# Gated network of a transformer layer: chunks of 512 tokens in a loop, or chunks of 1024 tokens with operations of 1024 columns, unrolled

**Trace summary.** One profiled execution on the slowest core, in us unless ns is written; L12 is line 12 of the kernel. 1 busy time (PEld: TensorE's weight loads), 2 busy tenths in 40 slices (PEclk: granted clock), 3 DMA queues, 4 the chain that ended last, 5 costly groups with the idle time before them and its releaser, 6 DMA issues. The chain is left out here.

```text
span 1841.0 us, 22699 instructions
## 1 busy us (share of the span) xinstructions
PE 1651.9 (90%) x6342; PEld 849.7 (46%) x6342; DVE 1327.5 (72%) x1653; ACT 1106.2 (60%) x1555; POOL 1147.4 (62%) x710
## 2 busy tenths in 40 slices
PE   2999989999989998989998998749999999999995
PEld 1433333333333333433333332227766666667663
DVE  6268775676685566775566777428899998998996
ACT  2257664445674454765445765217878778778774
POOL 0037664564655554655555568508898898988985
PEclk8999999999999999999999998779999999999997
DMA  8201010023120023210012110164120211201101
GB/s 292 80 23 36 18 58 18 18 86 98 35 64 24 19 64 98 58 64 7 12 52 87 41 35 12 47 214 202 47 92 11 80 46 51 85 23 68 46 11 57
DMA packets 82400, 114.11 MB, mean 62 GB/s; under 512 B 11778, under 2 KB 45066, under 8 KB 81418
## 3 DMA queue, kind: packets, MB, share of 16 engines
q1 hardware_dynamic: 82314, 113.07, 18.3%
HBM read 70.59 MB, written 42.33 MB: 61 GB/s over the span
## 5 line engine op out<-in xcount | busy, mean ns | idle before, releaser
L591 POOL TENSOR_TENSOR part_sum<-part_sum,probs 128x1024 f32<-128x1024 f32 x192 | 453.9, 2364 | 241.8 <-ACT probs L700 229.0
L696 ACT ACTIVATE probs<-score_psum 128x1024 f32<-128x1024 f32 x256 | 249.3, 1023 | 272.1 <-PE score_psum L1046 269.1
L1495 PE MATMUL ffn_psum<-x_parts,w 128*128 (+1 forms) x1408 | 361.0, 401 | 34.7 <-DMA x_parts<-x_parts_scratch 14.3
L825 DVE TENSOR_TENSOR probs<-probs,max_psum 128x1024 f32<-128x1024 f32 x256 | 299.1, 1209 | 59.6 <-PE max_psum L1064 49.0
L1316 POOL TENSOR_TENSOR gate_up_sum<-part 128x512 f32<-128x512 f32 x176 | 269.3, 1532 | 96.4 <-DVE part L1436 95.6
L1495 PEld LDWEIGHTS ffn_psum<-x_parts,w 128*128 128x128 f32 x1408 | 257.8, 189 | 124.3 <-DVE part L1436 25.7
L814 DVE TENSOR_TENSOR run_max<-score_psum,run_max 128x1024 f32<-128x1024 f32 x192 | 234.6, 1222 | 97.9 <-ACT probs L696 90.7
L700 ACT ACTIVATE probs<-probs 128x1024 f32<-128x1024 f32 x256 | 262.1, 1060 | 57.4 <-DVE probs L825 54.1
L1046 PE MATMUL score_psum<-qT,kT 64*128 64x512 f32 x1024 | 266.2, 636 | 31.1 <-DVE run_max L814 27.8
L1436 DVE SCALAR_TENSOR_TENSOR part<-ffn_psum,consts,part 128x512 f32<-128x512 f32 x352 | 248.0, 740 | 52.0 <-ACT part L1351 25.8
L1002 PE MATMUL general_psum<-probs,v 128*64 128x512 f32 x1024 | 239.0, 609 | 14.0 <-DVE x_out L858 8.1
(11 more groups left out here) (98 smaller groups left out, 1767.8 us busy)
## 6 DMA issues: line engine op xcount, KB each, us to landing
x_parts_scratch<-x_parts SPq DMA_DIRECT2D x64, 256.0 KB, 2.8
x_parts<-x_parts_scratch SPq DMA_DIRECT2D x7, 2048.0 KB, 7.8
x_in<-in_L_attn_x_dram SPq DMA_DIRECT2D x48, 256.0 KB, 2.7
ffn_values<-stage SPq DMA_DIRECT2D x33, 256.0 KB, 3.5
w<-ffn_values SPq DMA_DIRECT2D x11, 768.0 KB, 14.5
residual<-in_L_attn_x_dram SPq DMA_DIRECT2D x32, 256.0 KB, 3.3
x_scratch<-x_out SPq DMA_DIRECT2D x32, 256.0 KB, 2.6
residual<-x_scratch SPq DMA_DIRECT2D x8, 1024.0 KB, 5.3
```

The lines of the kernel that those rows point to most:

```text
L591: nc.gpsimd.tensor_tensor(part_sum[:], part_sum[:], probs[:, c % 2, t], ALU.add).then_inc(part_sum_step, 1)
L696: nc.scalar.activation(probs[:, c % 2, t], score_psum[:, g % 2], ACT.Copy).then_inc(raw_done, 1)
L825: nc.vector.tensor_tensor(probs[:, c % 2, t], probs[:, c % 2, t], max_psum[:], ALU.add).then_inc(add_done, 1)
L1495: last = nc.tensor.matmul(psum[:, bank, :], w[:, i, which * KT + k, :], x_part(ph.chunk_of(use), part, k), start=part == 0, stop=part == 1)
```

**Starting point.**

| | before |
|---|---|
| time, median of 3 runs | 1847.82 us (1847.46 to 1850.72) |
| profiled execution | 1843.07 us, span 1841.0 us |
| PE, DVE, ACT, POOL busy over the span | 90%, 72%, 60%, 62% |
| first matmul of the network | 1235.12 us, after PE had been idle 14.04 us for x_parts |
| 1500 to 1600 us: PE, DVE, ACT, POOL busy | 93.32, 93.96, 75.75, 89.39 us |
| same stretch: matmuls, granted clock | 382, 1.00 |
| 1800 to 1841 us: PE, DVE, ACT, POOL busy; granted clock | 20.09, 24.73, 19.70, 22.82 us; 0.77 |
| 16 matmuls of L1495 back to back, at 1806.28 us | 3.91 us |
| ACT, 128x512: L1351, L1368, silu, h_high (mean) | 704, 676, 633, 641 ns |
| ACT, 128x1024, L696 in attention (mean) | 1023 ns |
| POOL, 128x512: L1316, L1327 (mean) | 1536, 1512 ns |
| chain of waits, 1400 to 1700 us, longest in total | ACT for DVE h 43.9 us; POOL for DVE part 40.7 us |
| loads of x_parts, 2048 KB each | 7.8 us to landing |

**Reference program.**

```python
x = x + attention(layernorm(x), Wq, bq, Wk, bk, Wv, bv, Wo, bo)   # x: (4, 1024, 512) f32, 8 heads
# the gated network; the weights are 4-bit codes with one scale for each group of 128 inputs
I = 1408
gate_up = einsum('bsh,oh->bso', layernorm(x), w_gu)               # w_gu: (2816, 512)
gate, up = gate_up[..., :I], gate_up[..., I:]
h = silu(gate) * up
y = einsum('bsi,hi->bsh', h, w_down)                              # w_down: (512, 1408)
rms = sqrt(mean(y * y, axis=-1, keepdims=True) + 1e-6)
x = x + y / rms
```

**Modification.** Chunks have 1024 tokens (one batch entry), so there are 44 tiles in place of 88, each of twice the columns. PSUM is used as 4 slots of two banks in place of 8 of one bank; ACT, DVE and POOL work on 1024 columns in one instruction, while PE still issues 512 columns at a time, 4 matmuls to a use. The order of a tile's products is gate 0, 1, up 0, 1, gate 2, 3, up 2, 3; POOL adds the gate's sums at use 5 and up's at use 7. Silu, h and the sums are written in place, and there are two buffers of each in place of three. The product h of tile n-1 stands behind use 1 of tile n on DVE, the rest h_low behind use 7. Outputs are copied two token tiles at once, the mean and power are done for two token tiles at a time, and the loop is gone: all 44 tiles are unrolled. x is loaded by group of inputs (1024 KB each, 6 slots).

```diff
+TILES_F = BATCH * FI
+LAG_F = 2
+Y_PAIRS = ST // 2
+
+
+SQUARE_AT = ((3, 0), (3, 1), (3, 3), (3, 5), (3, 7), (4, 1), (4, 3), (4, 5))
+EPS_AT = ((3, 4), (4, 0), (4, 2), (4, 7))
+RMS_AT = ((3, 5), (4, 1), (4, 4), (5, 0))
+FINISH_AT = ((4, 1), (4, 5), (5, 1), (5, 3), (5, 5), (6, 1), (6, 3), (6, 5))
...
 def ffn_uses():
 
 
-    gate_up = lambda i: [("gate_up", i, n) for n in range(2 * GROUPS)]
-    down = lambda i: [("down", i, j) for j in range(KT)]
-    back = [("y", r) for r in range(CT)]
-    start = down(0) + [u for i in range(3, AHEAD) for u in gate_up(i) + down(i - 2)]
-    start = start[:-KT]
-    shared = down(LATE_DOWN) + [u for i in range(AHEAD, FI) for u in gate_up(i) + down(i - 2)]
-    first = gate_up(0) + gate_up(1) + gate_up(2) + start
-    body = shared + gate_up(0) + down(FI - 2) + gate_up(1) + down(FI - 1) + gate_up(2) + back + start
-    last = shared + down(FI - 2) + down(FI - 1) + back
-    return first, body, last
+    uses = []
+    for n in range(TILES_F + LAG_F):
+        if n < TILES_F:
+            uses += [("gate_up", n, m) for m in range(2 * GROUPS)]
+        if n >= LAG_F:
+            done = n - LAG_F
+            if done % FI == 0 and done:
+                uses += [("y", done // FI - 1, q) for q in range(Y_PAIRS)]
+            uses += [("down", done, j) for j in range(KT)]
+    return uses + [("y", BATCH - 1, q) for q in range(Y_PAIRS)]
 
 
...
-    BANKS = 8
-    first_uses, body_uses, last_uses = ffn_uses()
-    first, body, last_ring = Ring(first_uses, BANKS), Ring(body_uses, BANKS), Ring(last_uses, BANKS)
-    BODIES = CHUNKS - 1
-    SLOTS = 3
+    SLOTS = 4
+    uses = ffn_uses()
+    ring = Ring(uses, SLOTS)
+    X_SLOTS = 6
+    DOWN_SLOTS = 3
     out_tiles = out.rearrange("b (t p) f -> (b t) p f", p=P)
+
+    WHICH = (0, 0, 1, 1, 0, 0, 1, 1)
+    GROUP = (0, 1, 0, 1, 2, 3, 2, 3)
...
-        residual = sb("residual2", [P, CT, F])
-        x_parts = sb("x_parts", [P, 2, 2, KT, NC], f32r)
-
-
-        part = sb("part", [P, SLOTS, 4, NC])
-        gate_up_sum = sb("gate_up_sum", [P, SLOTS, 2, NC])
-        silu = sb("silu", [P, SLOTS, NC])
-        h = sb("h", [P, SLOTS, NC])
-        h_high = sb("h_high", [P, SLOTS, NC], f32r)
-        h_low = sb("h_low", [P, SLOTS, NC], f32r)
-        down_part = sb("down_part", [P, SLOTS, KT // 2, NC])
-        yT = sb("yT", [P, KT, NC])
-        y = sb("y", [P, CT, F])
+        x_parts = sb("x_parts", [P, X_SLOTS, 2, SEQ], f32r)
+
+
+        gate_a = sb("gate_a", [P, 2, SEQ])
+        gate_b = sb("gate_b", [P, 2, SEQ])
+        up_a = sb("up_a", [P, 2, SEQ])
+        up_b = sb("up_b", [P, 2, SEQ])
+        h_high = sb("h_high", [P, 2, SEQ], f32r)
+        h_low = sb("h_low", [P, 2, SEQ], f32r)
+        down_part = sb("down_part", [P, DOWN_SLOTS, SEQ])
+        yT = sb("yT", [P, KT, SEQ])
+        y = sb("y", [P, ST, F])
+        residual = sb("residual2", [P, 4, F])
...
+        def part_of(n, m):
+            if WHICH[m]:
+                return up_a[:, n % 2] if m < 4 else up_b[:, n % 2]
+            return (gate_a if m < 4 else gate_b)[:, n % 2]
+
+        def flat(slot):
+            return psum[:, slot].rearrange("p a t -> p (a t)")
...
+            def load_x(c, k):
+                use = c * KT + k
+                s = use % X_SLOTS
+                if use >= X_SLOTS:
+
+                    before = use - X_SLOTS
+                    last = ("gate_up", before // KT * FI + FI - 1, (2, 3, 6, 7)[before % KT])
+                    sp.wait_ge(products_done, done(last))
+                sp.dma_start(x_parts[:, s].bitcast(f32), x_parts_scratch[c][:, :, k, :]).then_inc(x_loaded[s], 16)
...
        @block.gpsimd
+            for use in uses:
+                if use[0] == "gate_up":
+                    _, n, m = use
+                    if m == 5:
+                        wait_emptied(pool, use)
+                        nc.gpsimd.tensor_tensor(gate_a[:, n % 2], gate_a[:, n % 2], gate_b[:, n % 2], ALU.add
+                                                ).then_inc(gate_sum_ready, 1)
+                    if m == 7:
+                        wait_emptied(pool, use)
+                        nc.gpsimd.tensor_tensor(up_a[:, n % 2], up_a[:, n % 2], up_b[:, n % 2], ALU.add
+                                                ).then_inc(up_sum_ready, 1)
+                    if n // FI and (n % FI, m) in RMS_AT:
+                        inverse_rms(n // FI - 1, 2 * RMS_AT.index((n % FI, m)))
+                if use[0] == "down":
+                    _, n, j = use
+                    if on_gpsimd(j) and n % FI:
+                        wait_emptied(pool, use)
+                        if n % FI > 1:
+                            pool.wait_ge(y_added, added(n - 1, j))
+                        nc.gpsimd.tensor_tensor(yT[:, j, :], yT[:, j, :], down_part[:, added(n, j) % DOWN_SLOTS],
+                                                ALU.add).then_inc(y_added, 1)
+            for q in range(Y_PAIRS):
+                inverse_rms(BATCH - 1, 2 * q)
...
        @block.scalar
+            for use in uses:
+                bank = ring.bank[use]
+                if use[0] == "gate_up":
+                    _, n, m = use
+                    if m % 2 == 0:
+
+                        if m == 0 and n >= 2:
+                            act.wait_ge(h_ready, n - 2 + 1)
+                        if m == 2 and n >= 2:
+                            act.wait_ge(h_low_ready, n - 2 + 1)
+                        if m == 4 and n >= 2:
+                            act.wait_ge(gate_sum_ready, n - 2 + 1)
+                        if m == 6 and n >= 2:
+                            act.wait_ge(up_sum_ready, n - 2 + 1)
+                        act.wait_ge(products_done, done(use))
+                        nc.scalar.activation(part_of(n, m), flat(bank), ACT.Copy,
+                                             scale=group_scale(n, m)).then_inc(emptied[bank], 1)
+                    if m == 4 and n:
+                        round_h(n - 1)
+                    if m == 7 and n < LAG_F:
+                        silu(n)
+                    if n // FI and (n % FI, m) in SQUARE_AT:
+                        square_y(n // FI - 1, SQUARE_AT.index((n % FI, m)))
+                if use[0] == "down":
+                    _, n, j = use
+                    if on_gpsimd(j):
+                        act.wait_ge(products_done, done(use))
+                        if n % FI == 0:
+                            target = yT[:, j, :]
+                        else:
+                            number = added(n, j)
+                            target = down_part[:, number % DOWN_SLOTS]
+                            if number > DOWN_SLOTS:
+                                act.wait_ge(y_added, number - DOWN_SLOTS)
+                        nc.scalar.activation(target, flat(bank), ACT.Copy, scale=consts_of["down"](n % FI, j)
+                                             ).then_inc(emptied[bank], 1)
+                    if j == 1 and n + LAG_F < TILES_F:
+                        silu(n + LAG_F)
+                    if n == TILES_F - 2 and j == KT - 1:
+                        round_h(TILES_F - 1)
+                if use[0] == "y":
+                    copy_y(use[1], use[2])
+                    if use[1] == BATCH - 1:
+                        square_y(use[1], 2 * use[2])
+                        square_y(use[1], 2 * use[2] + 1)
...
        @block.vector
+            def multiply_h(n):
+                dve.wait_ge(silu_ready, n + 1)
+                dve.wait_ge(up_sum_ready, n + 1)
+                nc.vector.tensor_tensor(up_a[:, n % 2], gate_a[:, n % 2], up_a[:, n % 2], ALU.mult
+                                        ).then_inc(h_ready, 1)
+
+            def low_h(n):
+                dve.wait_ge(h_high_ready, n + 1)
+                if n >= 2:
+                    dve.wait_ge(products_done, done(("down", n - 2, KT - 1)))
+                nc.vector.tensor_tensor(h_low[:, n % 2], up_a[:, n % 2], h_high[:, n % 2].bitcast(f32), ALU.subtract
                                         ).then_inc(h_low_ready, 1)
...
+            for use in uses:
+                bank = ring.bank[use]
+                if use[0] == "gate_up":
+                    _, n, m = use
+                    if m % 2:
+
+                        wait_emptied(dve, ("gate_up", n, m - 1))
+                        dve.wait_ge(products_done, done(use))
+                        nc.vector.scalar_tensor_tensor(part_of(n, m), flat(bank), group_scale(n, m), part_of(n, m),
+                                                       ALU.mult, ALU.add).then_inc(emptied[bank], 1)
+                    if m == 1 and n:
+                        multiply_h(n - 1)
+                    if m == 7 and n:
+                        low_h(n - 1)
+                    if n // FI:
+                        c, at = n // FI - 1, (n % FI, m)
+                        if at in EPS_AT:
+                            add_eps(c, 2 * EPS_AT.index(at))
+                        if at in FINISH_AT:
```

(137 more changed lines are left out.)

253 lines of the change are left out of this document (22 added, 231 removed).

**Effect.** New time over old: 1.0301, so slower.

The change makes the kernel slower: 1904.66 us (median of 4 runs, 1901.81 to 1904.74) against 1847.75 us, ratio 1.0301 with a 95% interval of 1.0283 to 1.0318. The profiled execution has a span of 1902.9 us against 1841.0 us. The forecast was 1838 us, range 1788 to 1882 us.

The account below looks back on a forecast made before the run. DVE was taken to bound the gated network: 0.4 us saved per 1024-token tile, times 44, about 18 us, less about 4 for first loads and 5 for the tail, net about 10 us faster, 1838 us, range 1788 to 1882.

Parts of the forecast that it names:

- The price of an eviction: DVE in the gated network: an eviction of 1024 columns takes 1.27 us, six replacing twelve of 740 ns.
- a floor well below the pace of before: PE in the gated network: 48 matmuls of a 1024-token tile need about 11.5 us with transposes, against 13.2 us before.
- The forecast saving: Gated network: pace falls to 12.8 us per 1024 tokens, 0.4 us saved, times 44, about 18 us.
- the size of h and h_low: DVE in each 1024-token tile: the two operations take 1.65 us each, waits for POOL's additions included.
- the idle time of DVE: DVE in each 1024-token tile: idle time of four coarse slots brings 12.2 us of work to a 12.8 us pace.
- my worst case: Each tile: both h and h_low fall into a running POOL addition and take 2.2 us or more each.
- the four coarse slots: Gated network's PSUM slots: their idle time takes the tile from DVE's 12.2 us to a pace of 12.8 us.
- the forecast 12.2: DVE's time per 1024-token tile, with evictions, h and h_low at 1.65 us each and 1.3 us for finish operations.
- the strongest way to the other side: Each tile: h and h_low both meet a running addition, 2.2 us or more each; pace 13.6 us, about 1875 us.
- the larger first loads of x: Start of the gated network: loading x in larger first pieces costs about 4 us.

**Why the prediction was wrong.**

**The main cause of the outcome.** The changed kernel is 57 us slower mainly because the change moved two DVE operations, the product h and its rest h_low, forward in DVE's in-order queue. In the kernel before, h stands behind the eviction of use 3 and h_low behind the down evictions. In the changed kernel they stand behind use 1 and use 7, right ahead of evictions whose two-bank PSUM slots PE needs next, and there each waits for one of POOL's additions of 1024 columns: h takes 2.74 us in the mean, h_low 2.11, where 1.22 is what they need. PE then stood idle for 88.8 us of 500 in front of its gate and up products, against 17.3 before. With nothing but these two operations put back to their old places the changed kernel took 1865.9 us in place of 1904.7, and the time from its first to its last gate or up product fell from 620.7 to 579.5 us, with 574.7 in the kernel before. That is 41 of 46 us of this stretch. What the new places would cost in the kernel before, with eight slots and 512 columns, no run shows; so the share of the order alone and the share of the order together with coarse slots are not separated. The buffers, two in place of three, are not the cause: the changed kernel's list of waits from 1300 to 1800 us has none in which ACT, DVE or POOL waits for a buffer to be free.

**The rest is the tail.** Behind the last gate or up product the changed kernel takes 42.1 us, the one before 31.2: one tile's down products, additions, transposes and finish are for 1024 tokens in place of 512. In the changed kernel POOL's last two additions take 4.66 us (2.48 before), and from the first transpose to the end there are 17.0 us against 13.0. I read this off the two traces and made no run for it alone; it did not go away in any variant with full additions (40.7 to 45.0 us). Nor do the additions explain it: with all of them cut to 8 columns the tail is 35.4 us in the changed kernel and 25.8 in the one before, still 10 us apart.

```profile
1881.08 4.66 POOL L1281 TENSOR_TENSOR yT<-yT,down_part 128x1024 f32<-128x1024 f32 x2 [2.91 <-ACT down_part L1349]
...
1885.88 5.35 PE L1468 MATMUL ffn_psum<-ident,yT 128*128 128x128 f32 x32 [3.90 <-POOL yT L1281]
```

**The price of an eviction: right.** I had put an eviction of 1024 columns at 1.27 us, and 1.27 to 1.28 was measured; POOL's additions were put at 2.36 us, and 2.42 (yT) and 2.49 (gate) were measured, but 3.30 for up, which meets h_low. That PE has a floor well below the pace of before was right too, but it is 10.9 us for 1024 tokens, not 11.5 (three times the 3.91 us for 16 matmuls, from which I had worked it out, are even 11.7): with h_low out of the way and POOL's additions cut to 8 columns the tiles came every 10.9 us. The forecast saving, 0.4 us in each 1024-token tile, did not come: with h and h_low in their old places the stretch of the products still took 4.8 us more than in the kernel before.

**The step that failed: the size of h and h_low, and the idle time of DVE.** I had said that an operation of DVE on two SBUF tensors that begins within one of POOL's ends only after it, and that additions of 2.4 us can double this wait. That was right. I then sized h and h_low at 1.65 us each, about half-way between free (1.22) and the 2.2 us of my worst case, and gave 0.6 us of idle time to the four coarse slots; the places of the two operations in the queue had no term at all. They took 2.74 and 2.11 us, 1.55 us more per tile. Over 44 tiles this is 68 us, about the whole miss of 67, but that agreement is partly luck, for other terms moved as well. By the stretch from 1300 to 1800 us DVE was busy for 12.5 us in a mean tile of 14.1, near the forecast 12.2, since the finish operations, with those of the mean, took 0.9 us and not 1.3 and successive DVE records overlap by 0.5 us. Its idle time was 1.6 us and not 0.6, most of it the wait for ACT's first eviction of a tile that PE had begun late.

The error was to take the wait as a thing of chance. The order is fixed and each plain tile is like the last: use 5's eviction releases POOL's addition of the gate, use 7's eviction follows on DVE, and h_low begins 1.3 us into that addition; h begins right behind use 1, 0.3 us into the second of POOL's down additions. I had named this very case as the strongest way to the other side, with 2.2 us each, a pace of 13.6 us and 1875 us. By my own terms two operations of 2.2 us give 13.9 us (12.8 and twice 0.55) and about 1888 us, above the end of my range; the sum was wrong there. The pace was 14.0 in the plain tiles, as h met nearly a whole addition (3.15 us).

The Trainium skill, "SBUF — State Buffer", section "Who interferes with whom", says that VectorE and GpSimd share one pair of ports and that this pair is "an exclusive lock". The traces agree: h begins 2.06 us before the end of an addition and ends 1.09 us behind it, and with POOL's additions made as two of 512 columns, at the same number of columns, h fell from 2.74 to 2.00 us.

**Four coarse slots are not "some idle time".** I had added 0.6 us per tile for them, independent of the wait. I now read the two as bound together: a slot is held for as long as what stands ahead of its eviction, and with four slots in flight, each worth about 0.9 us of PE (10.9 us for 12 uses), a blocked operation of 2 to 3 us reaches PE at once. In the kernel before, where eight slots are in flight and h takes 0.87 us in the mean, the longest wait of PE for a slot in front of its gate and up products was 0.5 us; in the changed one it was 3.8. That the number of slots alone is not the cause shows in the kernel before with four banks in rotation, 1862.3 us, 14 more. That the place in the queue counts even without long additions shows in the changed kernel with all additions cut to 8 columns, where putting h_low behind the down evictions was worth 30 us (1802.5 to 1772.3). That fewer slots make a bad place worse is argued from this and not shown by a run.

**How much POOL's additions weigh by themselves.** With every addition cut to 8 columns the changed kernel took 1802.5 us and the one before 1763.8: 102 and 84 us less. The additions are a large cost in both, and account for about 18 us of the difference between them; 39 us of it stayed with the additions gone. The theory that the wait for POOL is the whole loss fell with these runs. With h and h_low back in their old places h still took 2.35 us in the mean, so the wait was largely still there while 39 us had come back.

**Start.** I had given 4 us for the larger first loads of x. PE's wait for them was 15.33 us against 14.04: 1.3 us. The rest of the 5.0 us by which the first product is later lies in attention, which is unchanged; between the other runs of the changed kernel and its variants this start differed by up to 4 us, so nothing is to be read from it.

**What to carry to other kernels.**

Where a change both widens operations and reorders them, compare the two queues, old and new, operation by operation, and price the reordering by itself: here it was the larger part of the loss, and the forecast had no term for it. Before operations are made wider over a ring of buffers with fewer and larger slots, list for each in-order queue what stands directly ahead of each operation that frees a slot, and compare the longest of it, blocked, with the time that the ring lets the producer run ahead; busy shares don't show this. A wait between two engines whose order repeats in every tile is not a matter of chance: walk through one tile with the new durations and take the wait that comes out, in place of the mean of the old trace. Then look for the operation's slack: PE needs h_low only behind the eight products of the next tile, and putting it alone behind the down evictions was worth 30 us in the variant without long additions.

**What the runs showed of the hardware.**

- A VectorE operation on two SBUF tensors that begins within a GpSimd addition waits for the end of that one instruction, and then takes nearly its full time: for 1024 columns it ended 1.09 us behind the addition, for 512 columns 0.55 us behind (1.22 and 0.68 us alone). A next GpSimd addition is then delayed in its turn: the sum of up took 3.36 us in place of 2.40 where h_low ended within it.
- SCALAR_TENSOR_TENSOR on two SBUF tensors behaves in the same way as TENSOR_TENSOR: h took 2741 ns in the mean with either, and 1211 and 1212 ns at its fastest.
- SCALAR_TENSOR_TENSOR with one input in PSUM and one in SBUF did not wait: the 256 evictions of this form in the changed kernel took 1.27 to 1.29 us each, also the 153 that began well inside one of POOL's additions.
- Not each GpSimd instruction holds VectorE: in the changed kernel three finish operations (128x512, two SBUF tensors) began about 0.65 us before the end of POOL's inv_rms instruction on 128x2 elements and took 0.74 us, as elsewhere. No run here shows why.
- An operation of 128x2 elements waits as long: the mean_square operation took 0.16 us free and 2.32 us within an addition (start us, us, engine, instruction in the fence, DVE first, then POOL). It reads one SBUF tensor only. The Trainium skill, "GPSIMD Engine Reference", section "1. Specifications", names VectorE instructions in a two-port mode beside those with two SBUF inputs as the ones that contend; the 2.32 us fit that, though no run here shows which mode the instruction was in.

```profile
1595.56 0.16 DVE L1378 TENSOR_SCALAR mean_square<-square_sum 128x2 f32<-128x2 f32 x1
...
1603.29 2.32 DVE L1378 TENSOR_SCALAR mean_square<-square_sum 128x2 f32<-128x2 f32 x1
...
1603.18 4.77 POOL L1281 TENSOR_TENSOR yT<-yT,down_part 128x1024 f32<-128x1024 f32 x2
```

The second of the two begins 0.11 us after the first of POOL's two additions has begun, and ends with it.
